# The out-projection of an attention item placed behind the next item's first two turned scores, in all four layers

**Trace summary.** How to read it: one execution, slowest core, us unless ns; L and a number is a source line. 1 busy time by engine, 2 the same in 40 slices (tenths; PEclk the granted TensorE clock), 3 DMA queues, 4 the chain that set the end, 5 groups by cost and what they waited for, 6 DMA issues and landing times.

```text
span 510.8 us, 13011 instructions; the slowest of 8 cores (494.7 to 510.8 us)
## 1 busy us (share of the span) xinstructions
PE 383.2 (75%) x4828; PEld 309.4 (61%) x4828; DVE 280.7 (55%) x929; ACT 206.2 (40%) x519; POOL 101.2 (20%) x175
## 2 busy tenths in 40 slices
PE   1459776777686878878999999885678548977686
PEld 0337555556574656657998898554556426655566
DVE  6556665654566776774422434764754235666442
ACT  1214343353343453445555566242333403342244
POOL 7321133211211232110000110122311201132110
PEclk9999888899978996899999999998988866997779
DMA  5675664550656332200000220515320353453300
GB/s 143 88 117 106 124 97 99 102 196 15 82 95 53 47 59 40 35 4 2 1 2 5 29 31 13 54 24 45 37 31 2 27 37 34 49 46 39 33 2 21
DMA packets 59060, 26.35 MB, mean 52 GB/s; under 512 B 50215, under 2 KB 56488, under 8 KB 58920
## 3 DMA queue, kind: packets, MB, share of 16 engines
q1 hardware_dynamic: 59000, 25.54, 34.2%
HBM read 10.02 MB, written 0.26 MB: 20 GB/s over the span
## 4 chain that ended last, share of the span: by engine, by line
issue 78%; POOL 16%; PE 2%; DMA 2%; ACT 1%; SPq 0%; POOLq 0%; DVE 0%; ACTq 0%
POOL PARTS L426 5%; POOL RSTD L402 4%; POOL XB L418 4%; POOL PT L421 3%; DMA ROW<-rows 2%; PE OB L1040 1%; PE T L1027 1%; POOL GATE L413 1%; ACT PT L840 0%; PE OB L1007 0%; PE MB L1017 0%; ACT L840 0%; POOLq L417 0%; POOL CRSTD L406 0%; POOLq L147 0%
## 5 line engine op out<-in xcount | busy, mean ns | idle before, releaser
L792 ACT ACTIVATE PT<-T 77x512 f32<-77x512 f32 (+1 forms) x144 | 81.1, 592 | 111.9 <-PE T L986 110.0
L508 DVE TENSOR_REDUCE NEGM<-S 128x4 f32<-128x308 f32 (+1 forms) x144 | 83.0, 595 | 26.9 <-PE S L972 25.6
L972 PE MATMUL S<-QKS 125*128 125x128 bf16 (+1 forms) x576 | 54.3, 232 | 37.4 <-DMA QKS<-PARTS 35.4
L972 PEld LDWEIGHTS S<-QKS 125*128 125x128 bf16 x576 | 40.6, 112 | 54.9 <-DMA QKS<-PARTS 39.4
L402 POOL TENSOR_TENSOR RSTD<-VE,NHALF 128x1 f32<-128x1 f32 x55 | 30.1, 548 | 210.9 <-DVE VE L456 210.9
L986 PE MATMUL T<-QKS 128*128 128x128 bf16 (+1 forms) x576 | 57.6, 236 | 8.7 <-DMA QKS<-MT 5.3
L426 POOL TENSOR_TENSOR PARTS<-QK,PARTS 128x256 bf16<-128x256 f32 x36 | 24.1, 669 | 184.6 <-ACT PARTS L827 184.6
L515 DVE RECIPROCAL REC<-OB 128x128 f32<-128x128 f32 x36 | 34.5, 957 | 40.4 <-PE OB L1007 40.3
L799 ACT ACTIVATE XT<-A,COL 128x128 f32<-128x128 f32 x55 | 25.2, 458 | 74.2 <-PE A L917 74.1
L986 PEld LDWEIGHTS T<-QKS 128*128 128x128 bf16 (+1 forms) x576 | 42.9, 117 | 19.0 <-ACT PT L792 6.4
L917 PE MATMUL A<-TILE,XN 128*128 128x128 f32 x55 | 19.9, 361 | 42.9 <-DVE XN L462 39.8
(11 more groups left out here) (125 smaller groups left out, 550.0 us busy)
## 6 DMA issues: line engine op xcount, KB each, us to landing
QKS<-PARTS SPq DMA_DIRECT2D x216, 64.0 KB
W<-weights SPq DMA_DIRECT2D x14, 512.0 KB, 4.9
ROW<-rows SPq DMA_DIRECT2D x1, 896.0 KB, 8.6
W<-weights SPq DMA_DIRECT2D x3, 256.0 KB, 6.5
QKS<-QKS SPq DMA_DIRECT2D x1, 640.0 KB, 8.2
QKS<-MT SPq DMA_DIRECT2D x36, 12.0 KB
X<-x SPq DMA_DIRECT2D x1, 320.0 KB, 3.6
TILE<-tiles SPq DMA_DIRECT2D x1, 320.0 KB, 4.6
```

The source lines that it names most:

```text
L508: nc.vector.tensor_reduce(NEGM[:, it.n % 2, u:H:4], S_BANK[u % 2][:, 0:4 * it.keys].rearrange("p (h k) -> p h k", h=4), AX.X, ALU.max, neg ...
L792: nc.scalar.activation(PT[0:it.keys, it.n % 2, 4 * u:4 * u + 4, :].rearrange("p h s -> p (h s)"), T_BANK[u % 2][0:it.keys, :], ACT.Exp, sc ...
L972: last = nc.tensor.matmul(bank[:, i * it.keys:(i + 1) * it.keys], stack_of(it, h, 0, MAX_AT, S), stack_of(it, h, 1, MAX_AT, it.keys), star ...
```

**Starting point.**

| what | value |
|---|---|
| time, median of 3 runs | 514.29 us (511.57 to 515.36) |
| span of the profiled execution, slowest core | 510.8 us |
| spans of the eight cores | 494.7 to 510.8 us |
| TensorE matmul busy | 383.2 us (75%) |
| VectorE busy | 280.7 us (55%) |
| ScalarE busy | 206.2 us (40%) |
| GpSimd busy | 101.2 us (20%) |
| mean granted TensorE clock, the profiled core | 0.913 |

**Computes.**

```python
def layer(x, ctx):                       # the same form four times
    x = x + mha(norm(x), norm(x)) @ Wo_s + bo_s      # causal in layers 2 and 3
    x = x + mha(norm(x), ctx)     @ Wo_c + bo_c      # 77 keys
    return x + feed(norm(x))
```

**Change tried.** The out-projection of an attention item that is followed by another attention item is issued, in layers 2 and 3 too, in the next step behind the turned scores 0 and 1 of that next item. That is the case for seven items in each of the two layers. The waits and the matmul itself are the same.

```diff
         def out_later(it):
 
             after = item(it.n + 1) if it else None
-            return it is not None and it.att and it.layer < 2 and after is not None and after.att
+            return it is not None and it.att and it.layer < 4 and after is not None and after.att
```

**Estimate beforehand.** Layers 2 and 3 were taken as bound by a latency chain behind the residual add: 9.8 us later, less 2.2 given back, leaves 7.6, about 5.5 after slack, so 519.8 us, 8 times in 10 between 513 and 527.

**Effect.** The edit cost 1.4% of the run time.

| what | before | after |
|---|---|---|
| time, median | 513.63 us (511.57 to 515.36, 4 runs) | 521.01 us (516.71 to 522.07, 4 runs) |
| ratio to before, 95% interval | 1 | 1.014 (1.009 to 1.019) |
| time of the profiled execution, its span | not given, 510.8 us | 522.07, 520.3 us |
| mean of the eight spans, profiled execution | 504.2 us | 509.4 us |
| TensorE matmul busy, slowest core | 383.2 us | 393.3 us |

The kernel is 1.4% slower. The slowest core of the two executions is not the same one (core 2 before, core 0 after), so means over the eight cores are given too: the span rose by 5.2 us.

What follows compares the result with a forecast made beforehand.

Steps and rivals of the forecast that it cites:

- The forecast of 519.8 us and of a slower kernel: Whole kernel: 519.8 us, 8 times in 10 between 513 and 527; slower by over 1% with chance 0.54.
- the mechanism: Layers 2 and 3: TensorE's waits for normalised X (13.7 us) and stack DMA (13.6 us) hang on the residual add.
- The first term: Layers 2 and 3: add later by 1.04 us before 6 masked self items, 0.45 before 8 cross items; 9.8 us.
- The second term: TensorE no longer stands at the projection for the weighed heads, which gives back at most 2.2 us.
- The discount for slack: Some steps have slack (distance of five early in layer 2, VectorE still in row maxima): 7.6 us becomes about 5.5.
- The strongest way to the other side: Exponentials get scores 0.3 to 0.5 us earlier in 14 steps; stack DMA throughput hides the late add: about 511 us.

**Why the prediction was right, and which of its terms were not.**

The main cause of the slower time is the late residual add. In layers 2 and 3 a batch comes back after four items. The add of one item starts a chain over the moments and the normalised X to its transpose on TensorE, and in 8 of the 14 items on to Q and K and their DMA to scores that TensorE needs in the next step (in the other 6 a feed item follows). That chain had next to no slack. Moving the projection behind two groups of turned scores made the add late by 5.5 us in all over 14 items (it began 1.59 us after the start of the weighing of the heads, against 1.20 before, mean of the eight cores), and the mean core became 5.9 us longer, the slowest 7.4 us (521.01 against 513.63 us, ratio 1.014 with an interval of 1.009 to 1.019).

*The forecast of 519.8 us and of a slower kernel* held, and so did the mechanism. With the add alone held back until the two groups were done, and TensorE's order untouched, the kernel took 527.19 us against 516.41 (ratio 1.024). With TensorE's order as in the change and an add that waits for nothing (the projection's result left out) it took 512.51 us against 516.41 (ratio 0.993). With the projection one group further back, 535.21 us against 514.36 (ratio 1.046). Beside the late add the new order may cost up to some 2 us by itself: with the add freed, the mean span of the eight cores was 502.5 us with the late place and 500.5 us with the old one, the latter from two runs, too few to show it.

*The first term, 1.04 us for each of six masked steps and 0.45 us for each of eight cross steps, 9.8 us in all*, was near the truth for the projection and too large for the add. Against the start of the weighing the projection began 9.3 us later in all (0.67 us an item, mean of the eight cores), but the add followed the start of the projection after 0.51 us, not 0.78, which takes 3.8 us off: 5.5 us are left, 0.66 us in a masked step and 0.19 us in a cross step. The term took the length of the two groups for the lateness of the add. Before the change, the add was not free to start when the projection ended: VectorE still had row maxima to do. In the step of the kernel before from which the 1.04 us was read, the add began at 454.91 us, right at their end:

```profile
454.13 0.87 DVE L508 TENSOR_REDUCE NEGM<-S 128x4 f32<-128x308 f32 x2
```

In the kernel after, in that same step and on six of the eight cores, the projection began 0.69 us later and the add 0.45 us later (1.51 us behind the start of the weighing, against 1.06 or 1.07). On one core the add came 1.6 us later (2.84 against 1.22): there the granted clock was 0.50, the lower level of 1.2 GHz, from 460 to 462 us, and the two groups took 1.90 us, where they take 1.04 at a granted clock of 1.00.

*The second term, up to 2.2 us given back because TensorE no longer stands for the weighed heads*, is not seen in the time. That wait was 2.2 us before and 1.0 us after, so at most 1.2 us of it went, and the 9.3 us by which the projection began later have it in them already. And where the add waited for nothing, the late place was no faster than the old one (511.7 us, median of eight runs; 511.14 and 511.56 us in the two with the old place). TensorE came sooner to the waits behind: it waited 4.6 us less for the weighed heads and the exponentials, and 6.7 us more for the normalised X, the split maxima and the stacks.

*The discount for slack, from 7.6 to about 5.5 us*, had two reasons. One does not apply: all 14 items that the change moves are taken up again four items later, none after five. The other, that VectorE is often still in its row maxima when the projection ends, is what the trace shows, and it was put too low: 3.8 us, not 2.1. What was left of the lateness was paid for in full or more: 5.9 us of mean span for 5.5 us in the change, 10.7 for 8.3 with the add alone held back, 21.3 for 18.5 with the projection one group further back. Only the kernel with the maxima split ahead of the add paid a little less, 9.5 for 10.1, and each of these rises is known to 1 or 2 us only. The credit of 2.2 us, not seen as a term of its own, and the discount that was too small nearly cancel in the sum, so the closeness of the forecast (519.8 against 521.01 us) owes something to luck.

*What the prediction left out* are two things. VectorE works in order, so the split of the next item's maxima stood behind the late add as well, and TensorE's waits for it rose from 2.1 to 7.5 us on the slowest cores (2.2 to 8.4 in the mean of the eight). The Trainium skill says so in "PSUM — Partial Sum Buffer", section "Engine vs sequencer instructions": VectorE's queue is strictly first in, first out, and matmuls run in program order. The trace agrees: in one step the split, at 462.89 us, started only behind the add at 462.69, for which VectorE had stood 1.56 us. With the split put first the waits fell to 3.1 us, but those for the normalised X rose from 17.5 to 28.5 us and the time did not come back (ratio 1.0125 to the kernel before), so earlier maxima alone don't help. As that kernel's add was also 0.33 us later, a part of the cost may still be theirs.

The other is TensorE's clock. Its mean granted share fell as the add got later, from 0.915 of full speed before to 0.906 in the change and 0.893 with the projection one group further back. With the change's order of matmuls and the freed add it was 0.916. So it is the waiting, more than the order, that goes with a lower clock. What it cost the change is little: in the mean of the eight cores the same 4828 matmuls were busy 382.9 us before and 383.8 us after, 0.9 us of the 5.2 by which these executions differ, though on the slowest core it was 383.2 and 393.3 us. With more lateness it is more: 390.2 us with the add alone held back and 392.2 us with the projection one group further back. The two levels show in single rows: in one step of layer 3 the matmul that lays the mask took 0.62 us after, on the slowest core, at a granted clock of 0.50 (1.2 GHz) behind a wait of 1.91 us for a stack, and 0.38 us before at 1.00. The kernel before has such stretches too (0.61 us for the same matmul at 415.16 us). "TensorE: Matmul & The Clock Gate" of the Trainium skill, section "HAM oscillation — how this bites in real kernels", tells of a kernel whose matmuls fell to the lower of the two levels, 1.2 GHz, after each wait for a DMA. The rows here agree in direction, but not after each wait: in the kernel before, the same step came behind a wait of 1.09 us for a stack and ran at 1.00. How much of the lateness, and of the rise beyond it, is the clock's was not separated.

*The strongest way to the other side, 511 us because the stacks' DMA sets the pace and hides the late add*, fell. TensorE's waits for the stacks did get shorter, so a part of the lateness may have been hidden in them, but by 1.0 us only in the mean of the eight cores (19.1 to 18.1; 22.5 to 19.0 on the slowest core of each), while the waits for the normalised X grew by 3.9 us (13.9 to 17.8) and those for the split maxima by 6.2 (2.2 to 8.4). The exponentials did start ahead of the projection (461.36 against 461.91 us in one step), and with the add freed that alone made nothing faster than the old place did.

**What to carry to other kernels.**

Before an instruction is moved back to let others pass, look at what its result feeds and how many steps ahead the chain behind it is consumed. The projection had been put behind two groups in layers 0 and 1, where a batch comes back after five items; with four the same place makes the kernel slower (whether it is the distance that makes the difference, or whether the place pays in layers 0 and 1 at all, no run here shows). And take the delay from the start of the consumer, not from the length of what was put in between: the part in which the consumer's engine is busy anyway was free here, and the rest may be paid for in full, along with whatever stands behind the consumer on its in-order engine. Time that the moved instruction no longer waits for is not a gain by itself, as its engine may only come sooner to its next wait. And where the slowest core of two executions is not the same one, read the waits and busy times of all cores: here the slowest cores alone put 10.1 us on TensorE's busy time, and the mean 0.9.

**What the runs showed of the hardware.**

VectorE's normalisation (L462, 128x128 f32) took 0.33 to 0.47 us, but up to 2.21 us where GpSimd's fill of the 128x2048 probability tile (L421, 1.80 us) ran beside it. Rows of the kernel after:

```profile
464.38 2.21 DVE L462 TENSOR_SCALAR XN<-X,MV,RSTD 128x128 f32<-128x128 f32 x1
464.70 1.80 POOL L421 MEMSET PT<- 128x2048 f32 x1
466.64 0.47 PE L917 MATMUL A<-TILE,XN 128*128 128x128 f32 x1 [2.00 <-DVE XN L462]
```

TensorE stood 2.00 us for it, on the very chain that this study is about. The Trainium skill, "SBUF — State Buffer", section "Who interferes with whom", says that a `tensor_scalar` in a two-port mode and a GpSimd operation share a pair of ports: whoever issues first has them for its whole instruction, and the other waits. The row agrees with that in size, 2.21 us being the usual 0.4 plus the 1.80 of the fill. On who goes first it does not by the profile's start times: the normalisation started 0.32 us ahead of the fill and still ended 0.09 us behind it (whether that start is its issue, no row shows). In the kernel before this step's normalisation took 1.97 us, and all 55 normalisations were busy 32.3 us before and 33.2 after in the mean of the eight cores, so about 0.9 us of the rise may be of this kind. Moving the fill was not tried.

Held beside the kernel before, a wait of a few tenths of a microsecond for VectorE in 14 steps went with a mean granted clock over the eight cores that was 0.009 to 0.013 lower over a span of 510 us, and a longer one with 0.023. That such small waits show in the mean clock at all was not expected.
